# Packing unequal-ended edges to the left of each partition before a sort, in a four-layer graph network kernel

### What is the reference?

```python
_s = jax.random.randint(..., (25000,), 0, 50000); _d = jax.random.randint(..., (25000,), 0, 50000)
_loop = jnp.arange(50000)
src = jnp.concatenate([_s, _d, _loop]); dst = jnp.concatenate([_d, _s, _loop])
_o = jnp.argsort(dst, stable=True); src = src[_o]; dst = dst[_o]

# what each layer does with them, in short
agg = segment_sum(h[src], dst); out0 = relu(agg @ kernel * deg ** -0.5 + bias)              # layer 0
score = sigmoid(relu(concat(x[src], x[dst]) @ w_e1 + b_e1) @ w_e2 + b_e2)                    # layer 1
h_in = segment_sum((x[src] @ w_s2d + b) * score, dst) / in_deg; h_out = ...                  # and the other way
g = sigmoid(relu(concat(h_in, h_out) @ w_g1 + b_g1) @ w_g2 + b_g2); out1 = g * h_in + (1 - g) * h_out + x
# layer 2: two mean-aggregating layers; layer 3: attention with 4 heads over src -> dst, softmax per dst
x = layernorm(x + out)                                                                       # after each
```

### Which lines change?

The diff has four parts. In `load_edges`, after a running count of equal-ended edges, ten rounds of predicated copies (by 1, 2, 4, ... columns) move each partition's unequal-ended edges to its left. The first 448 columns then go into `carry` and `win`; what stands in the 336 columns behind them is written to the tail of the edge tables by two DMAs whose source has a stride of 16 bytes and whose runs are 8 bytes (128 x 336 runs each). In `sort_edges` the ranks, the one-hot rows and the scatters run over 448 tiles, without masks; equal-ended edges are counted for all 784 tiles by a one-hot row of places against a row of signs that ScalarE makes (128 x 448), 28 such tiles to 16 sorted ones, and the difference of neighbouring columns gives the count. The queue of addresses is 32 tiles deep and is freed and filled by 8. In `layer1` the order of stages is changed on VectorE, ScalarE and TensorE. In `layer3` VectorE's loop has bodies of eight groups in place of four. `rounds` is `octets` with its size as an argument.

```diff
+SELF = 28
+QUEUE = 32
+BATCH = 8
...
-        self.nt = -(-self.q // RING) * RING
+        self.nt = -(-self.q // SELF) * SELF
+        self.cols = self.nt // SELF * RING
+        assert self.npad < 1 << 16 and self.nt < 1 << 11
...
+def self_tiles(u):
+
+    return range(u * SELF // RING, (u + 1) * SELF // RING)
+
+
+def slots(place, n):
+    return slice(place, place + n) if isinstance(place, int) else bass.ds(place, n)
...
-            sp.wait_ge(filled, 3)
+            sp.wait_ge(filled, 2)
             for k in range(2):
                 sp.dma_start(dram["edges"][k][0:z.listed, :].rearrange("(p c) v -> p c v", p=P), fill[:, 0:z.nw, :]).then_inc(init_out, 16)
-                sp.dma_start(dram["edges"][k][z.listed:z.entries, :].rearrange("(p c) v -> p c v", p=P), fill[:, 0:NT, :]).then_inc(init_out, 16)
-            sp.wait_ge(init_out, 64)
+                sp.dma_start(dram["edges"][k][z.listed:z.listed + P * C, :].rearrange("(p c) v -> p c v", p=P), fill[:, 0:C, :]).then_inc(init_out, 16)
+            sp.wait_ge(rest_made, 4)
+            for k in range(2):
+                sp.dma_start(dram["edges"][k][z.listed + P * C:z.entries, :].rearrange("(p c) v -> p c v", p=P), rest_fill[:, :, k, :],
+                             allow_slow_non_contiguous=True).then_inc(init_out, 16)
+            sp.wait_ge(init_out, 96)
...
-            ch(dve.tensor_tensor(t["self_edge"][:, :], val[:, 0, :], val[:, 1, :], ALU.is_equal))
-            ch(dve.tensor_scalar(t["other_edge"][:, :], t["self_edge"][:, :], -1.0, 1.0, ALU.mult, ALU.add))
+            ch(dve.tensor_tensor(same[:, :], val[:, 0, :], val[:, 1, :], ALU.is_equal))
+            ch(dve.scalar_tensor_tensor(t["self_edge"][:, :], val[:, 0, :], 0.0, same[:, :], ALU.is_ge, ALU.mult))
+            ch(dve.tensor_scalar(keep[:, :], same[:, :], -1.0, 1.0, ALU.mult, ALU.add))
             for k in range(2):
-                ch(dve.tensor_copy(t["carry"][:, :, k, 0], val[:, 1 - k, :]))
-                ch(dve.tensor_copy(t["carry"][:, :, k, 1], val[:, k, :]))
-            every = slice(None)
-            floor_div(ch, dve, quo[:, :, :], tmp[:, :, :], val[:, :, :], GN)
-            ch(dve.scalar_tensor_tensor(val[:, :, :], quo[:, :, :], -float(GN), val[:, :, :], ALU.mult, ALU.add))
-            floor_div(ch, dve, t["place"][:, :, :], tmp[:, :, :], val[:, :, :], G)
-            ch(dve.scalar_tensor_tensor(val[:, :, :], t["place"][:, :, :], -float(G), val[:, :, :], ALU.mult, ALU.add))
-            ch(dve.scalar_tensor_tensor(t["win"][:, :, :], quo[:, :, :], float(G), val[:, :, :], ALU.mult, ALU.add))
+                ch(dve.tensor_scalar(pairs[:, :, k], val[:, k, :], 0.0, None, ALU.max))
+            ch(dve.memset(tmp[:, 0, :], 0.0))
+            ch(dve.tensor_tensor_scan(before_it[:, :], same[:, :], tmp[:, 0, :], 0.0, ALU.add, ALU.add))
+            ch(dve.tensor_tensor(hops[:, :], before_it[:, :], keep[:, :], ALU.mult))
+            ch(dve.tensor_scalar(left[:, :], before_it[:, NT - 1:NT], -1.0, float(NT), ALU.mult, ALU.add))
+            both = pairs[:, :, :].rearrange("p n k -> p (n k)").bitcast(I32)
+            for b in range(NT.bit_length()):
+                d = 1 << b
+                ch(dve.tensor_scalar(hop[:, :], hops[:, :], d, None, ALU.bitwise_and))
+                ch(dve.copy_predicated(both[:, 0:NT - d], hop[:, d:NT], both[:, d:NT]))
+                ch(dve.scalar_tensor_tensor(hopping[:, :], hop[:, :], 0.0, hops[:, :], ALU.is_gt, ALU.mult))
+                ch(dve.tensor_tensor(hops[:, :], hops[:, :], hopping[:, :], ALU.subtract))
+                ch(dve.tensor_tensor(hops[:, 0:NT - d], hops[:, 0:NT - d], hopping[:, d:NT], ALU.add))
+
+            of, out, q = val[:, 0, :], tmp[:, 0, :], quo[:, 0, :]
+            floor_div(ch, dve, q, out, of, GN)
+            ch(dve.scalar_tensor_tensor(of, q, -float(GN), of, ALU.mult, ALU.add))
+            floor_div(ch, dve, t["place"][:, :], out, of, G)
+            ch(dve.scalar_tensor_tensor(of, t["place"][:, :], -float(G), of, ALU.mult, ALU.add))
+            ch(dve.scalar_tensor_tensor(of, q, float(G), of, ALU.mult, ALU.add))
+            ch(dve.tensor_scalar(t["past_win"][:, :], of, -1.0, 0.5, ALU.mult, ALU.add))
+
             for k in range(2):
-                ch(dve.scalar_tensor_tensor(t["far_win"][:, k, :], t["self_edge"][:, :], FAR, t["win"][:, k, :], ALU.mult, ALU.add))
+                ch(dve.tensor_copy(val[:, k, :], pairs[:, :, k]))
+            dve.wait_ge(listing, 2)
+            ch(dve.tensor_scalar(keep[:, :], column[:, :], left[:, 0:1], None, ALU.is_lt))
+            for k in range(2):
+                ch(dve.scalar_tensor_tensor(tmp[:, 0, C:NT], val[:, 1 - k, C:NT], filler[:, 0:1], keep[:, C:NT], ALU.subtract, ALU.mult))
+                dve.tensor_scalar(rest_fill[:, :, k, 0], tmp[:, 0, C:NT], filler[:, 0:1], None, ALU.add).then_inc(rest_made, 1)
+                ch(dve.scalar_tensor_tensor(tmp[:, 1, C:NT], val[:, k, C:NT], float(z.npad), keep[:, C:NT], ALU.subtract, ALU.mult))
+                dve.tensor_scalar(rest_fill[:, :, k, 1], tmp[:, 1, C:NT], float(z.npad), None, ALU.add).then_inc(rest_made, 1)
+                dve.wait_ge(rest_made, 2 * k + 2)
+            ch(dve.tensor_scalar(left[:, :], left[:, :], float(C), 0.0, ALU.subtract, ALU.max))
+            ch(dve.tensor_scalar(t["many"][:, :], left[:, 0:1].to_broadcast([P, 2]), float(P * LATE + 1), None, ALU.mult))
+            for k in range(2):
+                ch(dve.tensor_copy(t["carry"][:, :, k, 0], val[:, 1 - k, 0:C]))
+                ch(dve.tensor_copy(t["carry"][:, :, k, 1], val[:, k, 0:C]))
+            of, out, q = val[:, :, 0:C], tmp[:, :, 0:C], quo[:, :, 0:C]
+            floor_div(ch, dve, q, out, of, GN)
+            ch(dve.scalar_tensor_tensor(of, q, -float(GN), of, ALU.mult, ALU.add))
+            floor_div(ch, dve, t["win"][:, :, :], out, of, G)
+            ch(dve.scalar_tensor_tensor(of, t["win"][:, :, :], -float(G), of, ALU.mult, ALU.add))
+            ch(dve.scalar_tensor_tensor(of, q, float(G), of, ALU.mult, ALU.add))
+            for k in range(2):
+                ch(dve.scalar_tensor_tensor(t["win"][:, k, :], val[:, k, 0:C], FAR, keep[:, 0:C], ALU.subtract, ALU.mult))
+            ch(dve.tensor_scalar(t["win"][:, :, :], t["win"][:, :, :], FAR, None, ALU.add))
...
-            def mask(i, c):
-                wait(act, used, fix(i, c, RING) - M + 3)
-                keep = t["other_edge"][:, bass.ds(fix(i, c, RING), 1)]
-                act.activation(before[:, c % M, :], t["before"][:, :], ACT.Copy, scale=keep).then_inc(masks, 1)
-                act.activation(after[:, c % M, :], t["after"][:, :], ACT.Copy, scale=keep).then_inc(masks, 1)
-                act.activation(every[:, c % M, :], t["ones"][:, :], ACT.Copy, scale=keep).then_inc(masks, 1)
+            def self_windows(i, c):
+                for m in self_tiles(c):
+                    tile = i.count(c, RING) * SELF + m % SELF
+                    wait(act, self_used, tile - MS + 1)
+                    act.activation(to_win[:, m % MS, :], t["iota_win"][:, :], ACT.Sign, bias=t["past_win"][:, bass.ds(tile, 1)]).then_inc(self_win, 1)
 
             def carry_on(i, c):
-                wait(act, sent[c % RING], (i + c // RING) * 32)
-                act.activation(carry[:, c % RING, :, :].rearrange("p k v -> p (k v)"),
-                               t["carry"][:, bass.ds(fix(i, c, RING), 1), :, :].rearrange("p o k v -> p (o k v)"),
-                               ACT.Copy).then_inc(carried, 1)
-            steps(act, [(0, mask), (10, carry_on)], 0, NT, RING)
+                if c % BATCH:
+                    return
+                r = c % QUEUE
+                wait(act, freed, i.count(c, BATCH) - QUEUED + 1)
+                act.activation(carry[:, r:r + BATCH, :, :].rearrange("p t k v -> p (t k v)"),
+                               t["carry"][:, bass.ds(i.count(c, 1), BATCH), :, :].rearrange("p t k v -> p (t k v)"), ACT.Copy).then_inc(carried, 1)
+            rounds(act, [(0, self_windows), (10, carry_on)], 0, NT, QUEUE)
...
             def one_hot(i, c):
-                r, tile = c % M, fix(i, c, RING)
-                wait(dve, used, tile - M + 3)
+                r, tile = c % M, i.count(c, 1)
+                wait(dve, rank, (tile - M + 3) * 2)
                 for k in range(2):
                     dve.tensor_scalar(hotw[:, r, k, :], t["iota_win"][:, :], t["win"][:, k, bass.ds(tile, 1)], None,
                                       ALU.is_equal).then_inc(hot, 1)
-                dve.tensor_scalar(hotp[:, r, :], t["iota_w"][:, :], t["place"][:, 0, bass.ds(tile, 1)],
-                                  t["self_edge"][:, bass.ds(tile, 1)], ALU.is_equal, ALU.mult).then_inc(lohot, 1)
+
+            def self_places(i, c):
+                for m in self_tiles(c):
+                    tile = i.count(c, RING) * SELF + m % SELF
+                    wait(dve, self_used, tile - MS + 1)
```

(124 more changed lines are left out.)

120 lines of the change are left out of this document (42 added, 78 removed).

### What did one profiled run look like?

How to read it: one execution, slowest core, us unless ns; L and a number is a source line. 1 busy time by engine, 2 the same in 40 slices (tenths; PEclk the granted TensorE clock), 3 DMA queues, 4 the chain that set the end, 5 groups by cost and what they waited for, 6 DMA issues and landing times. The chain is left out here.

```text
span 7731.6 us, 161873 instructions
## 1 busy us (share of the span) xinstructions
PE 6100.4 (79%) x36928; PEld 4311.6 (56%) x36929; DVE 5658.4 (73%) x21265; ACT 3813.5 (49%) x11776; POOL 4993.9 (65%) x4761
## 2 busy tenths in 40 slices
PE   5666766667456999588888886876999989899996
PEld 2232333223244666466666664776888867676775
DVE  7887887878576999577777775443566669888885
ACT  3444444444204666466666664222566645554553
POOL 4777777777627888476666664776666645444452
PEclk9889888988758999788888887999999989999998
DMA  7000000000006988687888884886899956555553
GB/s 266 29 1 1 1 1 1 1 1 1 6 1 180 271 271 270 189 212 211 215 213 213 211 216 126 238 233 191 240 255 254 254 162 173 151 153 153 153 161 101
DMA packets 694270, 1155.06 MB, mean 149 GB/s; under 512 B 144186, under 2 KB 376986, under 8 KB 694068
## 3 DMA queue, kind: packets, MB, share of 16 engines
q1 hardware_dynamic: 535060, 883.12, 39.3%
q0 software_dynamic: 159008, 269.75, 14.6%
HBM read 758.93 MB, written 393.94 MB: 149 GB/s over the span
## 5 line engine op out<-in xcount | busy, mean ns | idle before, releaser
L406 PE MATMUL ps_rank<-hotw,before_r 128*128 128x448 bf16 x1568 | 630.9, 402 | 569.7 <-DVE hotw L335 567.6
L440 POOL DMA_INDIRECT edges_dst<-carry_r,idx x784 | 768.2, 980 | 324.4 <-issue 224.9
L893 POOL TENSOR_TENSOR l_rstd<-l_rstd,pow 112x4 f32<-112x4 f32 x336 | 427.8, 1273 | 810.1 <-DVE l_rstd L888 803.4
L440 POOL DMA_INDIRECT edges_src<-carry_r,idx x784 | 769.4, 981 | 238.9 <-issue 221.0
L346 DVE CUSTOM_DVE_ANT_0 junk<-hotw,ps_rank 128x448 f32<-128x448 bf16 x1568 | 900.6, 609 | 0.0
L406 PEld LDWEIGHTS ps_rank<-hotw,before_r 128*128 128x128 bf16 x1568 | 166.9, 106 | 929.7 <-DVE hotw L335 821.9
L904 ACT ACTIVATE l_new<-l_res,l_shift,l_rstd 112x128 f32<-112x128 f32 x1344 | 553.6, 493 | 217.7 <-DVE l_shift L898 216.1
L406 PE MATMUL ps_rank<-hotw,after_r 128*128 128x448 bf16 x1564 | 617.1, 395 | 27.2 <-DVE pos L346 24.0
L406 PE MATMUL ps_rank<-hotw,every_r 128*128 128x448 bf16 x1566 | 613.1, 392 | 0.0
L927 POOL DMA_INDIRECT l_rows_in<-heads_rows,l_idx_in x448 | 515.8, 1151 | 133.0 <-issue 126.8
L927 POOL DMA_INDIRECT l_rows_in<-own_rows,l_idx_in x448 | 474.3, 1059 | 170.0 <-issue 148.7
(11 more groups left out here) (426 smaller groups left out, 18681.2 us busy)
## 6 DMA issues: line engine op xcount, KB each, us to landing
state_rows<-l_state SPq DMA_DIRECT2D x112, 469.0 KB, 4.1
heads_rows<-l2b_heads SPq DMA_DIRECT2D x112, 455.0 KB
l_late<-late_dst SPq DMA_DIRECT2D x224, 224.0 KB
x_rows<-l_new SPq DMA_DIRECT2D x224, 224.0 KB, 2.4
own_rows<-l_tab SPq DMA_DIRECT2D x112, 448.0 KB
other_rows<-l_tab SPq DMA_DIRECT2D x112, 448.0 KB
l_other<-other_rows SPq DMA_DIRECT2D x112, 448.0 KB, 6.8
l_own<-own_rows SPq DMA_DIRECT2D x112, 448.0 KB, 8.6
```

The source lines that it names most:

```text
L406: add = lambda part, at: pe.matmul(ps_rank[k][c % 2][:, 0:NW], part[:, at % M, :], hotw[:, at % M, k, :], start=False, stop=True, skip_gro ...
L440: pool.indirect_dma_start(dram["edges"][k], bass.IndirectOffsetOnAxis(ap=idx[:, r, k:k + 1], axis=0), carry[:, r, k, :], None, bounds_chec ...
L893: pool.tensor_tensor(self.rstd[:, b, :], self.rstd[:, b, :], self.t["pow"][0:W, 0:G], ALU.pow).then_inc(self.rstd_ready, 1)
```

### How long did it take before?

| What | Value |
| --- | --- |
| Median of three runs | 7729.07 us |
| The profiled execution's own time, and its span | 7733.29 us, 7731.6 us |
| Busy: TensorE matmul, VectorE, GpSimd, ScalarE | 6100.4, 5658.4, 4993.9, 3813.5 us |
| First edge arithmetic on VectorE (the cast of the ends) | starts at 36.74 us |
| First instructions of the sort; end of its last scatter's issue | 67.06 us; 2107 us |
| One VectorE pass over 128x784 float32, two operands (line 220) | 0.98 us |
| One VectorE pass over 128x784 float32, one operand (line 221) | 0.57 us |
| 65 to 2107 us: TensorE, VectorE, ScalarE, GpSimd busy | 1391.4, 1616.0, 881.4, 1537.7 us |
| Layer 1, line 1218: first and last start | 3293.2 and 4771.7 us, 112 groups |
| Layer 0's line 993, last start; layer 1's line 1148, first start | 3128.0 us; 3220.2 us |

### What happened to the run time?

The edit saved 6.8% of the run time.

The kernel after takes 7206.82 us (median of four, 7195.09 to 7210.29) against 7727.49 us before: ratio 0.9324, 95% interval 0.9308 to 0.9340. I had said 6970 us, 6850 to 7110: the direction held, the time lies outside the range.

A forecast was written before the change was run, and what follows sets the result against it. The prediction took the sort to be bound by GpSimd's scatters. Its terms summed as 7729 - 840 + 60 + 150 - 110 - 10 = 6979 us; it predicted 6970, with 6850 to 7110.

The forecast's parts named there:

- Sort: In the sort: going from 784 to 448 tiles at 2.57 to 2.65 us each, set by GpSimd's scatters, removes 840 us.
- VectorE, estimated at 2.31 us a tile: In the sort: VectorE's 2.06 us a tile grows to 2.31 with three quarters of another hotp pass, still under GpSimd's 2.57.
- VectorE's added passes in the load: Ahead of the sort: ten rounds of five passes, some 45 us, and about 15 us of further passes add 60 us, all exposed.
- The tail of the edge tables: Ahead of the sort: writing 86,016 runs of 8 bytes adds 150 us exposed, between 40 and 300.
- Layer 1's order: In layer 1: sigmoid and mix early in a step remove most waits of TensorE and GpSimd, gaining 110 us.
- Layer 3's bodies of eight: In layer 3: VectorE's larger loop bodies gain 10 us.
- The way to end slower: Late stages: over 448 unequal-ended edges in a partition loops them over 392 batches, about 97,000 us; thought very unlikely.

### Why was the prediction right in direction and wrong in size?

Main cause of the measured gain: the sort goes over 448 tiles in place of 784 and is set by GpSimd's scatters in both, at 2.57 and 2.58 us a tile, so it takes 1190 us in place of 2045. This is read from the traces cut into stages; no run changes the sort alone. Main cause of the miss: the DMAs in runs of 8 bytes, 176 us dearer than forecast, and layer 1's new order, forecast to gain 110 us, which gained nothing.

- Sort, forecast -840 us: measured -855 us. VectorE, estimated at 2.31 us a tile, stayed under GpSimd's 2.57: it was busy for 976 us of 1191, 2.18 us a tile.
- VectorE's added passes in the load, forecast +60 us: its last pass ends at 116.2 instead of 66.1 us, +50 us.
- The tail of the edge tables (what stands behind the 448 packed columns), forecast +150 us within 40 to 300: this term was mis-sized. Two DMAs in runs of 8 bytes held the core from 95 to 444 us, 326 us more than VectorE's work needed (another build of the kernel, with only layer 1's order changed, had 402 us for them). The forecast took 37 ns a packet from the load's earlier DMAs, whose packets held 680 bytes on average, and shaded the sum down on the thought that small packets may be cheaper. They were dearer: by the same measure, the packets' share of the engines' time, one took 116 ns, and with their overlap a run cost 65 ns of one engine. With the same bytes laid out in runs of 2688 bytes the kernel took 6876.04 us in place of 7206.82, which is within the range I gave, though partly because layer 3's surprise offset layer 1's. The Trainium skill, "DMA: Bandwidth & Descriptors", section "Rules for kernel authors", says that a strided last dimension becomes one descriptor per element and should be rearranged to be contiguous. Here the dimension before the last was the strided one, and the trace shows 86,048 packets for 86,016 runs of two elements: one for each contiguous run.
- Layer 1's order, forecast -110 us: this step failed. The waits named did vanish (TensorE's 2.5 us a group for the gate), but I took GpSimd's own work as fixed. The new order brings four of VectorE's wide passes (128x448, two inputs) together beside the gathers: the gathers of own rows went from 1.06 to 1.54 us, +215 us on GpSimd, and the layer took 1591.6 us after 1589.2. It is not traffic: with the loads of the late sums left out the layer took 1628.9 us. It is VectorE's passes: with the one-hot passes left out the layer took 1415.8 us with gathers of 1.01 us, and with those passes only moved between the two stages of dot products, nothing left out, both kinds of gathers together took 197 us less and the layer 1544.0 us in place of 1600.5.
- The Trainium skill, "SBUF — State Buffer", section "Who interferes with whom", says that a VectorE instruction with two SBUF inputs contends with a GpSimd instruction that reads SBUF, and infers that descriptor generation does not suffer from tensor_tensor. The first half agrees with the slow gathers here, which read their indices from SBUF; the inference does not fit a gather of 2.44 us beside two-input tensor_tensor passes. Here the measurement decides; which of the gather's own accesses waits, no run here separates.
- Layer 3's bodies of eight, forecast -10 us: the layer gained 63.5 us, and not for this reason. With half bodies put back, and the tail in long runs, it took 1261.8 us against 1278.4: the longer bodies cost 17 us there. VectorE's pauses ahead of the layer's first stage fell from 74.7 us in the kernel before to 36.5 us in the kernel after, 38 of the 63.5 us, and to 4.0 us with the same half bodies in the changed program. The packets of the instruction queue fell there from 69 to 23, so the pauses may be fetches of the loop's code; that, and that the place of the code in the program decides it, is only argued.
- The sum: 176 us too little for the tail and 112 us too much for layer 1, against 53, 15 and 10 us the other way for layer 3, the sort and VectorE's passes, come to 210 us of the 237 us miss. The other stages add 2 us, the rounding of 6979 to 6970 adds 9, the difference of the median from the profiled span 13, and that of the starting time from the span before 3.
- The way to end slower that the prediction named, a partition with over 448 unequal-ended edges that starts the loops over the late batches, did not occur: the last late stage took 64.6 us against 64.3.

### What carries over to other kernels?

Count the runs of a DMA, not its bytes, and price them by a small-run row or as unknown: here a swap of two dimensions in one SBUF tile was worth 331 us. When an order is changed to remove a wait, look also at what newly runs side by side: here wide two-input VectorE passes stretched GpSimd's indirect DMAs beside them from 1.06 to 1.54 us on average, and the engine off the critical path became the limit. Cut both profiles into stages before crediting a part of a diff: layer 3's 63 us stood in a stage whose edited line was not their cause.

### What was unexpected of the hardware?

- 86,016 runs of 8 bytes took 349 us over 16 DMA engines, 65 ns each; in three other programs with the same two DMAs they took 402, 399 and 395 us. Within the 349 us, SyncE's second issue took 166 us; with runs of 2688 bytes it took 0.43 us.
- An indirect DMA on GpSimd took 2.44 us in place of 0.95 to 1.02 when VectorE ran four 128x448 two-input passes back to back, and ended 0.82 us after the last of them; one that also met the 112x512 passes just ahead of these took 3.58 us and ended 0.82 us after the same pass.
- The same layer-3 loop with the same bodies spent 74.7 us in pauses of VectorE in one program and 4.0 us in another.
- A ScalarE Sign over 128x448 took 0.65 us; 784 of them hid behind the sort's scatters.
